# A two-layer graph convolution over 32 batches: the tops' small product behind both halves of the first layer, and the column sum first on VectorE

**Profiler page.** The page is one execution under the profiler, slowest core; times in us unless marked ns, Lnnn a source line. Parts: engine busy times, 40 slices in busy tenths (PEclk is TensorE's granted clock), DMA queues, the critical chain, the costliest instruction groups (busy, mean ns, idle before and its releaser), DMA issues.

```text
span 484.0 us, 7638 instructions
## 1 busy us (share of the span) xinstructions
PE 443.6 (92%) x1928; PEld 340.7 (70%) x1928; DVE 420.8 (87%) x776; ACT 336.3 (69%) x561; POOL 198.9 (41%) x580
## 2 busy tenths in 40 slices
PE   0479799999999999999999999999999999999993
PEld 0267578687777868777777868777786877778882
DVE  6998989999999998999999899999989999867452
ACT  3678859777776968767685976778697777754430
POOL 0140454424445543434545343454545244443122
PEclk9979989999999999999999999999999999999998
DMA  8900026062442707253261716235260622122224
GB/s 303 409 10 2 1 87 241 21 261 87 177 172 87 261 0 263 83 210 137 93 253 47 251 49 248 99 124 223 86 255 6 260 88 103 73 87 88 87 88 177
DMA packets 18329, 67.72 MB, mean 140 GB/s; under 512 B 1408, under 2 KB 1792, under 8 KB 18304
## 3 DMA queue, kind: packets, MB, share of 16 engines
q1 hardware_dynamic: 18304, 67.44, 37.3%
HBM read 33.88 MB, written 33.55 MB: 139 GB/s over the span
## 4 chain that ended last, share of the span: by engine, by line
PE 71%; DVE 17%; issue 6%; ACT 2%; DMA 1%; POOL 1%; SPq 0%; DVEq 0%; POOLq 0%; ACTq 0%
PE ps_main L953 56%; PE ps_fv L1034 12%; DVE h_lo L757 6%; DVE stats L671 4%; DVE x_sb L749 4%; PE ps_top L1015 3%; DMA x_sb<-x_in 1%; ACT h_f L406 1%; DVE h_lo L834 0%; ACT r_f L439 0%; ACT h_hi L416 0%; ACT r_hi L449 0%; POOL x_sb L579 0%; DVE cols L774 0%; DVE x_sb L743 0%
## 5 line engine op out<-in xcount | busy, mean ns | idle before, releaser
L439 ACT ACTIVATE r_f<-ps_main,relu_bias 128x1024 f32<-128x1024 f32 x64 | 71.6, 1118 | 75.4 <-DVE relu_bias L784 44.5
L406 ACT ACTIVATE h_f<-x_sb,neg_mr,rstd 128x1024 f32<-128x1024 f32 x64 | 78.8, 1233 | 49.7 <-DVE neg_mr L709 41.2
L533 POOL TENSOR_TENSOR h_lo<-h_f,h_hi 128x1024 fp32r<-128x1024 f32 x28 | 68.0, 2430 | 84.7 <-ACT h_hi L416 84.3
L579 POOL TENSOR_TENSOR x_sb<-x_sb,delta 128x2 f32 x256 | 70.1, 315 | 75.4 <-DVE x_sb L749 46.8
L749 DVE SCALAR_TENSOR_TENSOR x_sb<-ps_main,bias,x_sb 128x1024 f32<-128x1024 f32 x63 | 80.7, 1280 | 22.2 <-PE ps_main L953 18.1
L765 DVE SCALAR_TENSOR_TENSOR r_lo<-r_f,r,r_hi 128x1024 fp32r<-128x1024 f32 x64 | 82.9, 1295 | 8.0 <-ACT r_hi L449 8.0
L953 PE MATMUL ps_main<-h_hi,w_lo 128*128 128x512 f32 x256 | 83.5, 408 | 6.0 <-POOL w_lo L608 5.5
L671 DVE BATCH_NORM_STATS2 stats<-x_sb 128x6 f32<-128x512 f32 x128 | 80.3, 677 | 2.5 <-DMA x_sb<-x_in 2.5
L953 PE MATMUL ps_main<-h_hi,w_hi 128*128 128x512 f32 x256 | 81.9, 402 | 0.0
L953 PE MATMUL ps_main<-r_hi,w_lo 128*128 128x512 f32 x252 | 79.2, 396 | 0.0
L953 PE MATMUL ps_main<-r_hi,w_hi 128*128 128x512 f32 x252 | 79.1, 396 | 0.0
(11 more groups left out here) (67 smaller groups left out, 462.7 us busy)
## 6 DMA issues: line engine op xcount, KB each, us to landing
out<-x_sb SPq DMA_DIRECT2D x31, 1024.0 KB, 4.0
x_sb<-x_in SPq DMA_DIRECT2D x30, 1024.0 KB, 4.8
x_sb<-x_in SPq DMA_DIRECT2D x4, 512.0 KB, 5.2
out<-x_sb SPq DMA_DIRECT2D x1, 512.0 KB, 3.3
out<-x_sb SPq DMA_DIRECT2D x2, 256.0 KB, 3.4
w_t<-w_t_in SPq DMA_DIRECT2D x1, 256.0 KB, 8.9
ident<-ident_in SPq DMA_DIRECT2D x1, 64.0 KB, 15.7
bias<-b_in SPq DMA_DIRECT2D x2, 1.0 KB, 8.6
```

What stands on the lines that cost most here:

```text
L406: nc.scalar.activation(h_f[:, bb % HS, c], x_sb[:, bb % XS, c], ACT.Relu, bias=neg_mr[:, g, e, c:c + 1], scale=rstd[:, g, e, c:c + 1], acc ...
L439: nc.scalar.activation(r_f[:, e, m], ps_main[:, m * N:(m + 1) * N], ACT.Relu, bias=relu_bias[:, g, m, e:e + 1], scale=1.0 / DEG ** 2, accu ...
L533: nc.gpsimd.tensor_tensor(h_lo[:, bb % HS, c], h_f[:, bb % HS, c], h_hi[:, bb % HS, c].bitcast(F32), ALU.subtract).then_inc(q["h_lo_pool"], 1)
L579: last = nc.gpsimd.tensor_tensor(x_sb[:, i, :, bass.ds(v, 1)], x_sb[:, i, :, bass.ds(v, 1)], delta[:, after, :, e, t:t + 1], ALU.subtract)
```

**Timings so far.**

| quantity | value |
|---|---|
| time, median of 3 runs | 486.54 us (485.84 to 486.74) |
| profiled execution: time, span | 485.78 us, 484.0 us |
| busy: PE, DVE, ACT, POOL | 443.6, 420.8, 336.3, 198.9 us (92, 87, 69, 41%) |
| chain that ended last, share | PE 71%, DVE 17%, issue 6%, ACT 2% |
| 365 to 393 us, busy of 28: PE, DVE, ACT, POOL | 27.51, 25.93, 20.93, 12.91 us |
| 27 to 58 us, PE busy of 31, granted clock | 27.21 us, 0.91 |

**Task.**

```python
h = jnp.maximum(_layernorm(x, axis=-1), 0.0)
# _construct_adj(h, 8): fv = h.mean(axis=1); sim = nf[:, :, None] * nf[:, None, :]
#   _, idx = top_k(sim, 9); adj[idx[1:]] = 1; symmetrised; diagonal = 1
# _gc: einsum('bij,bjh->bih', adj / deg, x @ W.T + b)
h1 = jax.nn.relu(_gc(swapaxes(h, 1, 2), adj, W, b1))
h2 = _gc(h1, adj, W, b2)
x = x + swapaxes(h2, 1, 2)
```

**Modification.** On PE the small product moves behind the second half of the even batch's first layer; the last one, which has only corrections, moves from the last pair's start to between the two halves of batch 30's second layer. Filler matmuls of 132 columns run ahead of the first sums (90) and between the sums and the first product (60). On DVE the pair begins with the column sum and the output half; the subtractions, the top-8 steps and the fixes are in another order. On ACT and POOL the pair is in another order too. The last batch's fix runs at the start of POOL's last pair, and the flag is made and loaded within the last pair, on SyncE ahead of the waits for the stores. In the opening the rounding of the weights comes earlier on ACT; the rest of the openings of DVE and ACT, which changes in the order of the same calls alone, is left out here.

```diff
@@ -200,9 +200,10 @@
         def general_sync(sp):
+            general = load_least(sp)
             for i in range(XS):
                 sp.wait_ge(x_stored[i], 16 * (B // XS + (NH if i == XS - 1 else 0)))
-            with sp.If_ne(load_least(sp), 0):
+            with sp.If_ne(general, 0):
...
@@ -381,6 +381,8 @@
                 if s.has(off, B):
                     act.wait_ge(q["fv_ready"], s.pair(off, plus=1))
+                    if s.has(off - 2, B):
+                        act.wait_ge(q["signed"], s.pair(off - 2, plus=1))
                     nc.scalar.activation(sim[0:2, 0:N], ps_fv[0:2, :], ACT.Copy).then_inc(q["fv_copied"], 1)
...
@@ -450,25 +452,25 @@
             def pair(s):
-                count_positive(s, 0)
                 norm_h(s, 3, 0)
                 norm_h(s, 3, 1)
                 high_h(s, 3, 0)
+                high_h(s, 3, 1)
                 relu_half(s, 0, 0)
-                high_h(s, 3, 1)
                 relu_half(s, 0, 1)
                 high_r(s, 0, 0)
                 high_r(s, 0, 1)
+                count_positive(s, 0)
+                copy_sums(s, 2)
                 relu_tops(s, 0)
-                copy_sums(s, 2)
-                norm_h(s, 4, 0)
-                norm_h(s, 4, 1)
                 relu_tops(s, 1)
-                high_h(s, 4, 0)
                 relu_half(s, 1, 0)
                 high_r(s, 1, 0)
                 relu_half(s, 1, 1)
+                norm_h(s, 4, 0)
                 high_r(s, 1, 1)
+                norm_h(s, 4, 1)
+                high_h(s, 4, 0)
                 high_h(s, 4, 1)
...
@@ -476,37 +478,37 @@
                 norm_h(one, 2, 1)
+                act.wait_ge(consts_loaded, 48)
+                nc.scalar.activation(w_hi[:], w_t[:], ACT.Copy).then_inc(w_ready, 1)
                 norm_h(one, 3, 0)
...
@@ -578,7 +582,11 @@
                     last = nc.gpsimd.tensor_tensor(x_sb[:, i, :, bass.ds(v, 1)], x_sb[:, i, :, bass.ds(v, 1)],
                                                    delta[:, after, :, e, t:t + 1], ALU.subtract)
-                last.then_inc(q["fixed"], 1)
+                last.then_inc(q["last_fixed" if last_batch else "fixed"], 1)
+
+            def last_fix(s):
+                if isinstance(s.turn, int) and s.k == B:
+                    fix_batch(s, -1)
...
@@ -590,23 +598,24 @@
             def pair(s):
+                last_fix(s)
                 low_h(s, 2, 0)
                 low_h(s, 3, 1)
                 fix_tops(s, -2)
+                keep_flag(s, 0)
+                fix_tops(s, -1)
                 power(s, 4)
-                fix_tops(s, -1)
                 gather(s, 2)
-                keep_flag(s, 0)
 
             def opening():
                 one, two = Step(-2), Step(0)
                 first_power(0)
                 first_power(1)
                 first_power(2)
-                first_power(3)
...
                 keep_flag(two, 0)
+                first_power(3)
...
@@ -792,14 +801,37 @@
+            def last_delta(s):
+
+                if isinstance(s.turn, int) and s.k == B - 2:
+                    copy_delta(s, 2)
+
             def copy_delta(s, off):
 
-                if s.has(off - 2, B):
+                if s.has(off - 2, B) and (s.has(off, B) or s.k == B - 2):
                     g = (s.k + off) // 2 % 2
                     small = ps_top[:, 0:2 * C * COLS].rearrange("p (m e k) -> p m e k", m=C, e=2)
                     dve.wait_ge(q["top_ready"], s.pair(off, plus=1))
                     for m in range(C):
                         nc.vector.tensor_copy(delta[:, g, m], small[:, m, :, FIX:]).then_inc(q["delta_ready"], 1)
+
+            loaded = []
+
+            def find_least(s):
+
+                if not isinstance(s.turn, int) or s.k != B:
+                    return
+                dve.wait_ge(q["flags_ready"], B // 2)
+                nc.vector.tensor_reduce(least_signs[0:2], flags[0:2], AX.X, ALU.min).then_inc(q["least_steps"], 1)
+                dve.wait_ge(q["least_steps"], 1)
+                nc.vector.tensor_scalar(least[0:2], least_signs[0:2], N - 0.5, None, ALU.is_lt
+                                        ).then_inc(q["least_ready"], 1)
+
+            def keep_least(s):
+
+                if isinstance(s.turn, int) and s.k == B:
+                    dve.wait_ge(ident_loaded, 16)
+                    loaded.append(load_least(dve))
...
@@ -840,102 +872,99 @@
             def pair(s):
+                sum_top(s, 0)
+                out_half(s, -2, 1)
                 low_h(s, 2, 1)
-                out_half(s, -2, 1)
-                sum_top(s, 0)
+                low_h(s, 3, 0)
                 bn(s, 4, 1)
                 small_vectors(s, 0)
-                bn_end(s, 4)
-                low_h(s, 3, 0)
                 copy_delta(s, 0)
                 bn(s, 5, 0)
+                low_r(s, -1, 1)
                 bn(s, 5, 1)
-                low_r(s, -1, 1)
+                find_least(s)
+                low_r(s, 0, 0)
+                out_half(s, -1, 0)
+                top_first(s, 2)
+                bn_end(s, 4)
                 bn_end(s, 5)
-                low_r(s, 0, 0)
-                top_first(s, 2)
+                out_half(s, -1, 1)
                 variance(s, 4)
                 top_drop(s, 2)
-                out_half(s, -1, 0)
+                top_rest(s, 2)
+                top_next(s, 2)
+                keep_least(s)
                 shift(s, 4)
-                top_rest(s, 2)
-                out_half(s, -1, 1)
-                top_next(s, 2)
+                low_r(s, 0, 1)
+                top_find(s, 2)
+                top_clamp(s, 2)
                 fix(s, 0)
-                top_find(s, 2)
-                low_r(s, 0, 1)
-                top_clamp(s, 2)
+                fix(s, 1)
+                last_delta(s)
+                out_half(s, 0, 0)
                 low_r(s, 1, 0)
-                fix(s, 1)
-                out_half(s, 0, 0)
                 bn(s, 6, 0)
...
@@ -1001,9 +1030,16 @@
+                if s.has(off, B):
+                    small_product(s, off)
+
+            def last_tops(s):
+                if isinstance(s.turn, int) and s.k == B - 2:
+                    small_product(s, 2)
+
+            def small_product(s, off):
+
                 tops, fixes = s.has(off, B), s.has(off - 2, B)
-                if not tops and not fixes:
-                    return
                 g = (s.k + off) // 2 % PAIRS
                 if fixes:
...
@@ -1038,11 +1074,18 @@
+            def keep_busy(count):
+                for _ in range(count):
+                    nc.tensor.matmul(ps_spare[0:ROWS, 0:2 * ROWS], pick_row[:, 0, :],
+                                     pick_row[:].rearrange("p e n -> p (e n)"), start=True, stop=True)
+
             def opening():
                 one, two = Step(-2), Step(0)
                 pe.wait_ge(consts_done, 1)
+                keep_busy(90)
                 sums(one, 2)
                 sums(one, 3)
+                keep_busy(60)
                 pe.wait_ge(consts_loaded, 48)
                 pe.wait_ge(w_ready, 2)
                 first_product(two, 0, 0)
...
@@ -1057,8 +1100,8 @@
             def pair(s):
                 first_product(s, 0, 0)
+                first_product(s, 0, 1)
                 top_product(s, 0)
-                first_product(s, 0, 1)
                 sums(s, 2)
                 sums(s, 3)
...
@@ -1066,6 +1109,7 @@
                 first_product(s, 1, 0)
                 first_product(s, 1, 1)
                 second_product(s, 0, 0)
+                last_tops(s)
                 second_product(s, 0, 1)
```

More of the change, by code:

```diff
@@ L172, in gnn_kernel @@
         top_steps idx_ready gathered top_summed top_ready bias_ready r8_steps r8_ready rest_ready delta_ready
-        top_relued m1_done r_made fix_steps rho_ready fix_ready fixed r_hi_ready r_lo_ready m2_half m2_done out_done last_out
+        top_relued m1_done r_made fix_steps rho_ready fix_ready fixed last_fixed r_hi_ready r_lo_ready m2_half m2_done out_done last_out
         flags_ready least_steps least_ready vec_fence pool_fence sp_fence
@@ L220, in general_pool, with general_vector @@
                                             ).then_inc(q["g_std"], 1)
-        def general_vector(dve):
-            dve.wait_ge(ident_loaded, 16)
-            with dve.If_ne(load_least(dve), 0):
+        def general_vector(dve, general):
+            with dve.If_ne(general, 0):
                 with dve.Fori(0, B) as b:
@@ L478, in opening @@
                 norm_h(one, 2, 1)
+                act.wait_ge(consts_loaded, 48)
+                nc.scalar.activation(w_hi[:], w_t[:], ACT.Copy).then_inc(w_ready, 1)
                 norm_h(one, 3, 0)
+                high_h(one, 3, 0)
                 norm_h(one, 3, 1)
-                high_h(one, 3, 0)
                 high_h(one, 3, 1)
                 copy_sums(one, 2)
+                norm_h(two, 2, 0)
                 count_positive(two, 0)
-                norm_h(two, 2, 0)
```

(88 more changed lines are left out.)

**Forecast.** PE was taken as the bound, waiting only for DVE's column sum in steady pairs. Gains of 6.5 us (steady pairs), 2 (fillers), 3 (first pair's wait) and 2 (end) sum to 13.5 us, forecasting 473.0 us, range 467.5 to 479.0.

**Effect.** Run time went down by 2.7%.

The changed kernel takes 473.25 us (median of 4 runs, 472.59 to 474.13), the kernel before 486.64 us beside it (4 runs): ratio 0.9729, 95% interval 0.9705 to 0.9752. The profiled executions have spans of 470.8 and 484.0 us, 13.2 us apart.

A forecast was written before the change was run, and what follows sets the result against it.

The forecast's parts named there:

- Where the wait would end: First layer's second half on PE: the output half, now directly behind the column sum, comes in time by a few tenths.
- The steady pairs: PE's wait for the column sum at the tops' small product: 6.5 us gained over 12 to 13 pairs.
- Why the sum was late: DVE's column sum stands behind the store half of the batch before; PE idles 0.61 us in the pair shown.
- The room that the prediction saw on VectorE: DVE in the steady stretch: busy about 25.9 of 28 us a pair, room for a pair of some 27.3.
- The small product's move: On PE, behind both first-layer halves: bias 2.8 us later, ScalarE's rectified halves still done before the second layer asks.
- The opening: Start of the kernel: about 2 us from fillers and 3 us from the first pair's shorter wait.
- The fillers: Filler matmuls ahead of the first product: remove about 2 us of its slow running, 1.05 us per two matmuls against 0.62.
- The wait of 3.42 us in the first loop pair: At the first pair's small product: shrinks to about 1 us, 3 us gained with the slow matmuls behind it.
- The end: After the flag is written: loading it earlier, with the last fix moved forward, gives 2 us.
- The other side: DVE, ScalarE, GpSimd miss slots, PE waits 0.7 us more in 13 pairs, fillers delay sums: 490 us; slower 0.05.

**Why the prediction was right, and where its sum was not.**

**The main cause.** The time fell from 486.64 to 473.25 us (0.9729) because VectorE's pair now begins with the column sum and the output half, with the subtraction that makes h_lo behind them. With these three calls reordered and nothing else, the kernel took 472.42 us (0.9732, 0.9716 to 0.9748). All other parts of the change together net nothing that can be measured. The wait for the column sum is gone: over twelve pairs PE was busy for 327.10 of 334.17 us before, and with the three calls reordered for all of 324.00.

**Where the wait would end: right.** The prediction said that PE is the bound and waits only for the column sum, and that the output half, now ahead of h_lo, would still come in time for the second half of the first layer. In the changed kernel it ends 0.7 us before PE takes up that half, and PE is busy for all of 323.08 us over twelve pairs.

**The steady pairs: the term that was mis-sized.** It was put at 6.5 us over 12 to 13 pairs, the idle time of 0.58 us (6.9 over 12) alone. Twelve pairs gave 11.06 us, 0.92 each. The rest: the small product added 1.08 us to the chain behind the wait and 0.81 without one (0.27), and its move behind both halves gave 0.08 (a pair took 27.00 us with it put back, 26.92 without). The idle time of a wait was not the wait's whole cost.

**Why the sum was late: not seen.** The prediction laid it to the sum's place behind the output half; it read the order and not the durations. VectorE's h_lo (the subtraction that makes the low part) took 1.17 to 1.23 us alone, and 2.35 us in the pair near 390 us, where it began 1.15 us into GpSimd's own h_lo of 2.41. In each kernel where VectorE's began during GpSimd's, it ended about 1.1 us after GpSimd's; where VectorE's began 0.3 us ahead, it was GpSimd's that took 3.1 us in place of 2.4. The page SBUF — State Buffer of the Trainium skill (section "SBUF: two separate sides") says that a VectorE operation with two SBUF inputs and a GpSimd operation that reads SBUF take a shared pair of ports as an exclusive lock, and that the later one is blocked. These ends agree; only where the starts lay within 0.1 us of each other does the record not tell who is held (VectorE's took 3.57 us when 0.10 ahead and 1.21 when 0.03 ahead). Without the extra 1.18 us the sum would have been done near 392.4 us, ahead of PE's 393.1 (an estimate from these durations). With the column sum alone moved, h_lo stayed at 2.47 us and the kernel took 478.84 us, about half of the gain; with the output half ahead of it too, h_lo fell out of the overlap to 1.22 us and the other half came. In the changed kernel h_lo still overlaps, 1.87 us in most pairs, but behind the sum and the output half, where PE doesn't wait for it. No run moved GpSimd's h_lo and left VectorE's order, so the overlap's part in the old wait is worked out from durations and not shown by itself. The room that the prediction saw on VectorE, 25.9 of 28 us busy, was larger than it read: with the three calls reordered the same instructions kept it busy for 295.45 us over twelve pairs in place of 309.74.

**The small product's move: harmless only in company.** The prediction held that the bias, which comes later when the small product stands behind both halves, would still be in time. So it was in the whole change, and the move was then worth 0.08 us a pair. In the kernel before, alone, it cost 9% (529.5 us): the bias came later, then a high part that ScalarE makes behind it, then GpSimd's h_lo, and the sums waited 20.2 us for that, besides 11.0 us at the second half for the output half. VectorE's new order is needed beside the move (526.14 us without it); whether ScalarE's and GpSimd's new lists are needed too was not tried.

**The opening: one size near, its place and the other term wrong.** The fillers were put at 2 us, and without them the sums over the features in the first loop pair came 1.92 us later. The gain is not in the first product, where the prediction put it: without fillers it ran at full speed too, behind a wait of 1.34 us for the weights' low part where PE had waited 5.46 before, and what ran slow were the sums after a later wait of 3.14 us. The wait of 3.42 us in the first loop pair was to fall to 1, with the slow matmuls behind it, for 3 us. It stayed, 3.35 us, for the output half in place of the sum, and two matmuls behind it still took 1.05 us. With the three calls reordered alone it did fall, to 1.17 us, with one of 1.37 behind it at the sums. In both kernels VectorE is late there as the loop begins: two fix operations that take 0.36 to 0.43 us in later pairs take 2.55 before and 2.58 after. That was in the trace of before, and why they take so long was not tried. To the first loop pair's sums the changed kernel gained 1.63 us, where 5 were foretold for the opening.

**The end: right behind PE, given back ahead of it.** From PE's last matmul to the end of the span it was 8.07 us (475.93 to 484.0) and is 6.31 (464.49 to 470.8): 1.76 us, near the 2 foretold for loading the flag earlier and fixing the last batch earlier; no run took these parts alone. But in the last full pair no sums follow the small product, so PE waits 1.49 us for the half that needs the bias. From the end of the twelve pairs on the changed kernel is 0.28 us longer in all; with the small product put back between the halves it was 1.58 us shorter than in the changed kernel.

**So** the direction and the mechanism in the steady pairs were foreseen, but that the predicted 473.0 us stands so close to 473.25 is luck, because two errors cancel: the steady pairs gave 11.85 us (11.06 over twelve, 0.79 in the pair ahead of them) where 6.5 were foretold, and the opening and the end together 1.35 (1.63 less 0.28) where 7 were.

**The other side.** The prediction's case for a slower kernel was that the engines behind PE miss their new places and PE waits 0.7 us more a pair: 490 us. Such a miss is real and was priced too low: with VectorE's order put back in the changed kernel it took 526.14 us. A wait of 2.42 us there was followed by a granted clock of 0.51 for 3.35 us, the lower of the two levels (1.2 GHz), and a half product took 4.46 us in place of 2.80. The page TensorE: Matmul & The Clock Gate of the Trainium skill (section "What's actually happening") calls the throttled state the default that activity releases. This agrees: PE was busy throughout behind the wait, and the clock was back at 1.00 from 308.2 us on.

**What to carry to other kernels.**

When the bounding engine waits for a short operation, ask what the slower engine does ahead of it, and why each of those takes as long as it does: here one subtraction took twice its time because another engine ran its own at the same moment, and reordering three calls took it out of the way of the sum and of the output half. Busy time doesn't tell such a subtraction from one that works: compare the durations of the same form. Price a wait with what runs slower behind it, and not by its idle time alone. A move on the bounding engine and the reordering of its suppliers are one change: alone, the move cost 9%, and VectorE's order alone gave everything.

**What the runs showed of the hardware.**

- A VectorE subtraction of 128 x 1024 float32 from two SBUF inputs took 1.17 to 1.23 us, and 1.86 to 3.15 us in steady pairs when it began while GpSimd ran the same form (2.4 us); it then ended 1.07 to 1.10 us after GpSimd's. The profile counts the lost time as busy.
- Waits of 0.5 to 0.8 us left the granted clock at 1.00 over 334 us; a wait of 2.42 us was followed by 0.51.
- Eight matmuls of 36 columns added 0.81 us to the chain in a running stream and 1.05 to 1.08 us behind waits of 0.5 to 0.8.
